# Phase A of an attention + FFN layer: two-stage software pipeline over token tiles against one function per tile

## The edit

The two stages become one function, called tile by tile: the tile's own projections follow its normalization, and nothing of the next tile is emitted between them. `cos_sb` and `sin_sb` have one buffer in place of two. The squares for the norm are taken of the projection before RoPE (the rotation keeps the length), into the other half of `scrb`, and the PSUM tiles are released after the last instruction that reads each.

```diff
-    cos_sb = sbA("cos_sb", (128, 2 * TW), F32)
-    sin_sb = sbA("sin_sb", (128, 2 * TW), F32)
+    cos_sb = sbA("cos_sb", (128, TW), F32)
+    sin_sb = sbA("sin_sb", (128, TW), F32)
...
-    def A_stage1(tt):
+    def A_tile(tt):
...
-        return dict(tt=tt, own=own, tpar=tpar, xb=xb, xn_tok=xn_tok,
-                    tok_cos=tok_cos, tok_sin=tok_sin)
-
-    def A_stage2(ctx):
-        tt = ctx['tt']; own = ctx['own']; tpar = ctx['tpar']; xb = ctx['xb']
-        xn_tok = ctx['xn_tok']; tok_cos = ctx['tok_cos']; tok_sin = ctx['tok_sin']
...
-            state["pp_free"][par] = r3
-            state["pp_free"][2 + par] = r3
-            sq = em.emit("vector", (lambda tgt_all, off: lambda v: v.tensor_tensor(
-                scrb[:, 0:TW], tgt_all[:, off:off + TW], tgt_all[:, off:off + TW],
-                ALU.mult))(tgt_all, off), waits=[rtk])
+            state["pp_free"][par] = ev1
+            state["pp_free"][2 + par] = r2
+            sq = em.emit("vector", lambda v: v.tensor_tensor(
+                scrb[:, TW:2 * TW], scrb[:, 0:TW], scrb[:, 0:TW], ALU.mult),
+                waits=[ev1])
             state["scrb_war"][0] = sq
+            state["scrb_war"][1] = sq
             nm = em.emit("tensor", lambda t: t.matmul(
-                pnorm[0:1, :], ones_bf[:, 0:1], scrb[:, 0:TW], start=True, stop=True),
+                pnorm[0:1, :], ones_bf[:, 0:1], scrb[:, TW:2 * TW], start=True, stop=True),
...
-        state["rope_done"][tpar] = em.tok(S_VE)
-
-    actx = {}
+        state["rope_done"] = em.tok(S_VE)
+
     for tt in range(NTT):
-        actx[tt] = A_stage1(tt)
-        if tt >= 1:
-            A_stage2(actx.pop(tt - 1))
-    A_stage2(actx.pop(NTT - 1))
+        A_tile(tt)
```

More of the change, by code:

```diff
@@ L201, in build_nc @@
     pp = [pb2[:, 0:512], pb2[:, 512:1024], pb3[:, 0:512], pb3[:, 512:1024]]
-    state = dict(xt_free={}, rope_done={}, last_red=None,
+    state = dict(xt_free={}, rope_done=None, last_red=None,
                  wk_use={}, wq_use={}, pp_free=[None] * 4, scrb_war={},
                  prev_stats_consumed=None, nk_i=0, nq_i=0, xn_prev={})
-    def A_stage1(tt):
+    def A_tile(tt):
         own = tt < 2
@@ L218, in A_stage1 @@
         tok_x = tok_xq[3]
[L219 to L224, removed]
+        tok_cos = em.emit("sync", (lambda tt: lambda s: s.dma_start(
+            out=cos_sb[:, :], in_=dr["cos_t"][tt, :, :]))(tt),
+            waits=[state["rope_done"]], inc="dcos")
+        tok_sin = em.emit("sync", (lambda tt: lambda s: s.dma_start(
+            out=sin_sb[:, :], in_=dr["sin_t"][tt, :, :]))(tt),
+            waits=[state["rope_done"]], inc="dsin")
         for dc in range(NDC):
@@ L322, in proj_oc @@
             r1 = em.emit("vector", lambda v: v.tensor_tensor(
-                scrf[:, 0:TW], scrb[:, 0:TW], cos_sb[:, TW * tpar:TW * (tpar + 1)], ALU.mult),
+                scrf[:, 0:TW], scrb[:, 0:TW], cos_sb[:, :], ALU.mult),
                 waits=[tok_cos, ev1])
             r2 = em.emit("vector", (lambda prot: lambda v: v.tensor_tensor(
-                scrf[:, TW:2 * TW], prot[:, :], sin_sb[:, TW * tpar:TW * (tpar + 1)], ALU.mult))(prot),
+                scrf[:, TW:2 * TW], prot[:, :], sin_sb[:, :], ALU.mult))(prot),
                 waits=[rtk, tok_sin])
```

## The computation

```python
xn = _layernorm(x)
Q = xn @ Wq.T + bq; K = xn @ Wk.T + bk; V = xn @ Wv.T + bv   # 32 q heads, 8 kv heads, 64 wide
Q, K = _rope(Q, K)
w = softmax(Q @ K.T / sqrt(64)); attn = w @ V
ffn = (silu(xn @ w_gate.T) * (xn @ w_up.T)) @ w_down.T        # hidden 8192
return x + attn @ Wo.T + bo + ffn
```

## Baseline

| what | value |
|---|---|
| time before, median of 2 runs | 4428.98 us (4426.5 to 4431.47) |
| the profiled execution: its own time, its span | 4445.19 us, 4443.6 us |
| spans of the 8 cores | 4396.3 to 4443.6 us |
| busy: TensorE, VectorE, ScalarE | 75%, 21%, 29% of the span |
| L310, projection matmuls with `wk_sb` | 512 of them, 521 ns each on average |
| L362, V matmuls, in the first 1250 us | 438 of them, 412 ns each on average |
| L279, loads of a piece of x into `xf_sb`: issue to landing, median | 2.7 us |

### One profiled run, no edit

The page is one execution under the profiler, slowest core; times in us unless marked ns, Lnnn a source line. Parts: engine busy times, 40 slices in busy tenths (PEclk is TensorE's granted clock), DMA queues, the critical chain, the costliest instruction groups (busy, mean ns, idle before and its releaser), DMA issues.

```text
span 4443.6 us, 39195 instructions; the slowest of 8 cores (4396.3 to 4443.6 us)
## 1 busy us (share of the span) xinstructions
PE 3319.7 (75%) x14922; PEld 1219.5 (27%) x14922; DVE 916.8 (21%) x1025; ACT 1273.3 (29%) x1612; POOL 224.2 (5%) x428
## 2 busy tenths in 40 slices
PE   3563654444478877888678886599989959999899
PEld 0121211111122222222222222244434324444334
DVE  3333223333321122111321113200000011000000
ACT  1001011111127766777667775000000000000000
POOL 0000000000000000000000000011110001111000
PEclk8785877666688887888878887699999979999999
DMA  6233233223310000000000000699988868999886
GB/s 126 60 52 83 45 66 81 61 72 71 81 19 1 1 1 1 1 1 1 1 1 1 1 1 1 134 152 152 152 149 154 161 137 143 152 153 155 152 162 129
DMA packets 95349, 340.23 MB, mean 77 GB/s; under 512 B 10784, under 2 KB 10816, under 8 KB 90688
## 3 DMA queue, kind: packets, MB, share of 16 engines
q0 software_dynamic: 60608, 274.81, 36.4%
q1 hardware_dynamic: 34560, 62.93, 4.7%
HBM read 604.07 MB, written 8.39 MB: 138 GB/s over the span
## 4 chain that ended last, share of the span: by engine, by line
PE 43%; ACT 21%; DMA 15%; DVE 15%; issue 5%; POOL 1%; DVEq 0%; ACTq 0%; SPq 0%; POOLq 0%
ACT ptab L471 19%; PE pb L618 10%; PE pb L608 10%; DMA wo_sb<-wo_t 7%; PE pb L310 7%; PE pb L655 6%; DMA xf_sb<-x_t 4%; PE pb L362 3%; DMA xt_sb<-x_t 3%; DVE rz_sb L513 2%; DVE rz_sb L515 2%; PE pb L650 2%; DMA xf<-x_t 1%; DVE scrf L282 1%; DVE xt_sb L285 1%
## 5 line engine op out<-in xcount | busy, mean ns | idle before, releaser
L471 ACT ACTIVATE ptab<-pb,negb_sb 128x1024 bf16<-128x1024 f32 x1024 | 1037.1, 1275 | 410.8 <-PE pb L459 410.3
L608 PE MATMUL pb<-xt,wg_sb 128*128 128x512 bf16 x2048 | 474.1, 382 | 93.4 <-DVE xt L589 60.6
L484 PE MATMUL pb<-ptab,v_all 128*64 128x512 bf16 x1024 | 425.8, 416 | 67.2 <-DVE pb L443 62.5
L618 PE MATMUL pb<-xt,wu_sb 128*128 128x512 bf16 x2048 | 467.4, 382 | 0.0
L655 PE MATMUL pb<-gated,wd_sb 128*128 128x512 bf16 x2048 | 447.2, 379 | 0.0
L459 PE MATMUL pb<-qt_all,kt_all 64*128 64x512 bf16 x2048 | 418.8, 401 | 17.0 <-ACT ptab L471 16.4
L489 PE MATMUL pb<-ptab,v_all 128*64 128x512 bf16 x1024 | 428.3, 418 | 0.0
L624 ACT ACTIVATE silu_sb<-pb 128x512 bf16<-128x512 f32 x128 | 76.4, 597 | 1188.8 <-PE pb L608 1188.8
L498 PE MATMUL pb<-ptab,ones_bf 128*1 128x512 bf16 x1024 | 397.9, 389 | 0.0
L494 PE MATMUL pb<-ptab,ones_bf 128*1 128x512 bf16 x1024 | 397.8, 388 | 0.0
L513 DVE RECIPROCAL rz_sb<-pb 1x1024 f32<-1x1024 f32 x16 | 104.8, 6552 | 1054.6 <-PE pb L498 1054.6
(11 more groups left out here) (100 smaller groups left out, 2212.1 us busy)
## 6 DMA issues: line engine op xcount, KB each, us to landing
wg_sb<-wg_t POOLq DMA_DIRECT2D x128, 512.0 KB, 6.2
wu_sb<-wu_t POOLq DMA_DIRECT2D x128, 512.0 KB, 6.2
wd_sb<-wd_t POOLq DMA_DIRECT2D x32, 2048.0 KB, 16.5
xf_sb<-x_t SPq DMA_DIRECT2D x128, 256.0 KB, 2.7
xt_sb<-x_t POOLq DMA_DIRECT2D x32, 512.0 KB, 11.5
wk_sb<-wk_t POOLq DMA_DIRECT2D x32, 512.0 KB, 6.9
wq_sb<-wq_t POOLq DMA_DIRECT2D x32, 512.0 KB, 5.1
wo_sb<-wo_t POOLq DMA_DIRECT2D x32, 512.0 KB, 19.2
```

The lines of the kernel that those rows point to most:

```text
L471: exp_ab[(c, h)] = em.emit("scalar", (lambda par, h: lambda s: s.activation(ptab[:, 2048 * par + 1024 * h:2048 * par + 1024 * (h + 1)], ps ...
L484: em.emit("tensor", (lambda c, p, h, pt_a: lambda t: t.matmul(pava[0:64, 512 * h:512 * (h + 1)], v_all[:, VST * c + 65 * (2 * p):VST * c + ...
L608: mg = em.emit("tensor", (lambda par, dc: lambda t: t.matmul(pg[par][:, :], wg_sb[:, 2048 * par + 128 * dc:2048 * par + 128 * (dc + 1)], x ...
L618: mu_ = em.emit("tensor", (lambda par, dc: lambda t: t.matmul(pu[par][:, :], wu_sb[:, 2048 * par + 128 * dc:2048 * par + 128 * (dc + 1)], ...
```

## A guess before measuring

Phase A was taken as bound by a serial chain per token tile that the pipeline barely overlaps; 84.6 + 12 + 21 + 6 - 30 - 15, about 79 us off 4429, gave 4350 us, range 4322 to 4390.

## Timing with the edit

Faster: a run takes 2.0% less time than it did.

The kernel after the change takes 0.9797 of the time before (95% interval 0.9776 to 0.9818); on the 4429 us of before that is 4339 us, 90 us less. That is 2.0%, and the interval lies on both sides of 2%, so it is open whether the change is faster by over 2%. In many executions the cores of one die or of both run at a lower granted clock and take longer; times here are of executions without that, profiles are read from cores without it, and one kernel of the experiments had no execution without it.

The account below looks back on a forecast made before the run.

Parts of the forecast that it names:

- 84.6 of load: Phase A, x loads after the first tile's: they land under the tile ahead's last K projections and V, about 84.6 us less.
- 12 of issue: Phase A, tile borders: the gap between V's end and each x load's start, 2.1 us, goes, some 12 us in all.
- the statistics: Phase A: the 16 sum matmuls no longer hide under the x load, 3.5 to 6.2 us a tile, about 30 lost.
- the smaller terms: Phase A: 21 us gained on weight loads, 6 on the last tile's first projection, about 15 lost on tile 1's statistics.
- The weight load beside the normalization: Normalizations in phase A: weight loads no longer meet the f32 loads, 21 us gained in six tiles.
- Tile 1's statistics: Phase A, tile 1: statistics that ran under tile 0's normalization become exposed, about 15 of their 22 us lost.
- The last tile's first projection: End of phase A: this projection now runs under its own tile's normalization, 6 us gained.
- The squares and releases: Projections of phase A: they keep their order of instructions, so the new squares and earlier PSUM releases bring nothing.

## Looking back

### Why the prediction was right, and which term was mis-sized

The change brought 4429 us to about 4339 (ratio 0.9797); 4350 was forecast, with 4322 to 4390 as the range. The mechanism was right, and the sum fell 11 us short. It came so near in part by luck, for its terms were further off than their sum. Phase A was to lose 79 us and lost 98.4 on cores 4 to 7: the stretches ahead of the normalizations of tiles 2 to 7 gave 95.0 us where 67 had been added up (84.6 of load and 12 of issue, less 30 for the statistics), while the smaller terms came out some 10 us worse than priced, and some 4 us came back after phase A. Of the 28 us that the stretches gave beyond the sum, some 22 are the statistics and 6 the loads of other cores.

**The main cause is the x load, which TensorE no longer waits for.** Before, the pipeline asked for tile t+1's x while tile t still held its half of the buffer and tile t-1 was just being finished in the other; so each load started only when TensorE had ended a tile, and everything waited for it. In the changed order the half has long been free, and the load lands under the last projections and V. From TensorE's end with a tile to the next normalization, six tiles together fell from 235.5 to 140.5 us, 95.0 us, where phase A lost 98.4 us in all. It was shown from both sides. With only this load made to wait again, in the changed kernel, phase A ended at 1305 to 1320 us on the cores whose clock was as before, near where it ended before the change (1292 to 1317) and not as after it (1210 to 1212). With the old pipeline kept and only a third place for x added (the Q weights then shared the K weights' buffers), the kernel took 4331.8 and 4334.8 us against 4424.7: the whole gain, without the new order. (There the 22 us of the weight load, told below, are missing, and the 15 us of tile 1 are not paid.) The Trainium skill, "Perfetto Trace Analysis", section "Optimization Strategy", says that the same gap recurring on the engine that should be busy can mean there is no SBUF room for the next tile. The trace agrees: at every border from tile 2 on a stretch of 34 to 45 us without projections, and of 23 to 25 us once there was a third place.

**The statistics: the term that was mis-sized.** The prediction let the gain of the loads (84.6 us of load, 12 of issue) be eaten by 30 us, since the 16 sums no longer hid under the load: 3.5 to 6.2 us a tile. It measured 1.3 us a tile, some 8 us in six. From x's landing to the finished sums it was 12.8 us before (894.9 to 907.7 at the border shown, core 1); from V's end, with the sums now inside, it is 14.0 us (880.9 to 894.9 on core 5; 13.4 to 15.4 over tiles 2 to 7 of cores 4 to 7). The rows show two reasons, neither of them tried by itself. Not all 16 sums had been hidden: x lands in quarters, and the last four sums ran after the landing, 1.9 us. And TensorE's clock is higher now: all 16 sums take 3.6 us, 1.7 more than those four did. At the lower clock, where a sum came every 0.43 us, 16 would take 6.9 us (an estimate, 16 times 0.43), 5 more than the four, and that is what the prediction priced. Sums (L231) and matmuls of the squares (L243), core 1 before:

```profile
894.99 0.58 PE L231 MATMUL pb<-xt_sb,ones_bf 128*1 128x512 bf16 x1 [0.61 <-DMA xt_sb<-x_t]
...
895.80 1.06 PE L231 MATMUL pb<-xt_sb,ones_bf 128*1 128x512 bf16 x2
...
897.73 1.10 PE L243 MATMUL pb<-scrb,ones_bf 128*1 128x512 bf16 x2 [0.88 <-ACT scrb L239]
...
899.19 1.10 PE L243 MATMUL pb<-scrb,ones_bf 128*1 128x512 bf16 x2 [0.35 <-ACT scrb L239]
```

The same on core 5 after (the first sum starts at 880.79):

```profile
883.81 0.59 PE L231 MATMUL pb<-xt_sb,ones_bf 128*1 128x512 bf16 x2
...
885.29 0.90 PE L243 MATMUL pb<-scrb,ones_bf 128*1 128x512 bf16 x2 [0.88 <-ACT scrb L239]
...
886.54 0.90 PE L243 MATMUL pb<-scrb,ones_bf 128*1 128x512 bf16 x2 [0.35 <-ACT scrb L239]
```

Windows of these two stretches, core 1 before and core 5 after (from:to, length; busy us of PE, PEld, DVE, ACT and POOL with counts; granted clock, DMA share, GB/s); before, the 20 matmuls are the four late sums and 16 of the squares:

```profile
894.90:907.70 12.80, 9.59 (x20) 1.63 (x20) 0.00 (x0) 8.04 (x14) 0.00 (x0) 0.50 0.34 67
```

```profile
880.90:894.90 14.00, 10.65 (x32) 2.29 (x30) 0.00 (x1) 10.56 (x24) 0.00 (x0) 0.76 0.00 0
```

Before, TensorE had been idle for 7 us and then fed piece by piece as x came in, and the granted clock of the statistics was 0.50, the lower of the two levels (1.2 GHz). After, V's matmuls run up to the first sum; the granted clock is 1.00 from 877 to 888 us, the upper level (2.4 GHz), 13 sums take 2.97 us, and from 889 us, with the squares alone to be summed, it is 0.50 again; the whole stretch has 0.76. The Trainium skill, "TensorE: Matmul & The Clock Gate", section "Loop structure matters more than you think", sets a long DMA wait between matmuls, with the clock falling, against matmuls kept together while DMA overlaps; the trace agrees, 0.50 against 0.76.

**The loads of other cores.** The sum took the load from the chain of one core, the slowest. From TensorE's end with a tile to the next normalization, six tiles together varied by core, 218 to 247 us over the eight, because the loads did: 229.8 on the slowest core, 235.5 on cores 4 to 7, which is 6 us more to gain. After the change it is within 140 to 141 us on all four cores read. What is hidden no longer scatters.

**The weight load beside the normalization** was priced at 21 us: the normalizations of tiles 1 to 7 fell by 22.2 us. With that load alone held back in the kernel before, until the normalization had ended, the normalizations fell by 18 us, and the kernel took 4407.8 to 4413.9 us against 4424.7. The Trainium skill, "DMA: Bandwidth & Descriptors", section "Issuing engines are not separate DMA queues", says that transfers issued from different engines share the same 16 DMA engines and interleave; the trace agrees, an f32 piece of 6.15 us beside the weight load against 2.6 to 2.7 us alone.

**Tile 1's statistics**, priced at 15 us because they used to run under tile 0's normalization, cost 15.2.

**The last tile's first projection**, which now runs under its own normalization and was priced as a gain of 6 us, is not seen: all else in phase A came out 3.6 us worse. Part of it is a term that the sum left out: each tile's own first projection ends 0.94 us after its last normalized piece, where the evacuation used to start 0.15 us after it, some 6 us in eight tiles; without it a gain of some 3 us would be left of this term.

**The squares and releases** were said to bring nothing, and put alone into the kernel before they brought no gain (4436.0 us against 4423 to 4436).

### What to carry to other kernels

A software pipeline that emits the next tile's first stage ahead of this tile's second keeps one more buffer alive; with two places for the input it turns the prefetch into a load on demand. Before adding overlap between stages, write down when each buffer's last reader ends and when the next load into it can start; either give the load a place that is free, or drop the overlap if what it hides (here 15 us, the statistics of one tile) is less than the load. Here both came out alike: 4332 and 4335 us with a third place, about 4339 with the overlap dropped, which cost 15 us in tile 1 and gained 22 us in the normalizations. (A third place together with the held-back weight load was not tried.) And price the work that follows a removed wait by the clock that it will have, not by the rows that ran behind the wait: the 16 sums took 3.6 us, not the 6.9 of the estimate at the lower clock.

### What was not expected

The statistics ran at a granted clock of 0.50 behind an x load and at 0.76 right behind V's matmuls: 16 sums took 3.6 us, and the first pairs of squares came every 1.25 us, up to 889 us at the border shown, and every 1.46 us from there on, as they did before. So moving a load away also made the work behind it quicker. An x load itself took longer in the changed kernel (15.3 us median for a quarter against 13.7 on the same core), at no cost that shows, though in tiles 1 and 2 it landed with at most 4 us to spare; that the weight loads now under way with it are the reason was not tried. And of the 98.4 us that phase A lost, 94.0 us are seen in the span of cores 4 to 7: some 4 us came back in the later phases; no run here tells why.
